# Tokenising 64 images: groups of two row bands of every image in place of groups of eight whole images

### Which function is being tuned?

```python
# x: (64, 3, 224, 224); weight: (191, 769)
ps = p[..., 1:, :].reshape(B, Hp, Wp, Cin * K)            # K = 16 * 16
t_new = jnp.sqrt(jnp.sum(pt * pt, axis=-1, keepdims=True) - (K - 1) * C)
feat = jnp.concatenate([t_new, ps], axis=-1)
z = jnp.einsum('bhwf,of->bhwo', feat, weight) + bias
zt = jnp.sqrt(jnp.sum(z * z, axis=-1, keepdims=True) + C)
out = jnp.concatenate([zt, z], axis=-1).reshape(B, Hp * Wp, EMBED)
...
h = jnp.concatenate([h, txt], axis=1)                     # then attention, then experts
```

### What does the change do?

A group becomes two row bands of all 64 images, 128 partitions, and there are 7 groups of 14 columns. The odd group count puts the last group after the loops of pairs. Tiles with a partition per band (`R`) grow from 112 to 128, and the token and pixel views put the band ahead of the image.

```diff
--- before.py
+++ after.py
@@ -95,14 +95,14 @@
     B, Cin, HW, _ = x.shape
     P16 = 16
     NP = HW // P16
-    IMG = 8
-    R = IMG * NP
-    G = B // IMG
+    BANDS = 2
+    R = BANDS * B
+    G = NP // BANDS
     ROW = P16 * HW
     E = tok_w.shape[1] + 1
     CH = Cin * 2
     LOADED = 8 * Cin
-    assert R <= 128 and G % 2 == 0 and G >= 4 and P16 * P16 == 256
+    assert R <= 128 and NP % BANDS == 0 and G % 2 == 1 and G >= 5 and P16 * P16 == 256
     ident = sb_const["ident"]
 
     def sb(name, shape, dt=F32):
@@ -152,9 +152,9 @@
                          ).then_inc(weights_in, 16)
 
             def load_group(g, p):
-                images = x[bass.ds(g * IMG, IMG)].rearrange("i c (hp f) w -> c hp i (f w)", f=P16)
                 for c in range(Cin):
-                    sp.dma_start(pix[p][:, c, :], images[c]).then_inc(pix_in[p], 16)
+                    bands = x[:, c].rearrange("i (hp f) w -> hp i (f w)", f=P16)[bass.ds(g * BANDS, BANDS)]
+                    sp.dma_start(pix[p][:, c, :], bands).then_inc(pix_in[p], 16)
 
             load_group(0, 0)
             load_group(1, 1)
@@ -164,6 +164,9 @@
                     sp.wait_ge(gathered, (g - 1) * NP)
                     sp.wait_ge(sq_done, (g - 1) * NP)
                     load_group(g, p)
+            sp.wait_ge(gathered, (G - 2) * NP)
+            sp.wait_ge(sq_done, (G - 2) * NP)
+            load_group(G - 1, 0)
 
         @block.tensor
         def _(pe):
@@ -209,6 +212,7 @@
             with pe.Fori(1, G // 2) as pair:
                 group(2 * pair, 0, False)
                 group(2 * pair + 1, 1, False)
+            group(G - 1, 0, False)
 
         @block.vector
         def _(dve):
@@ -255,11 +259,10 @@
             gather(0, 0, 0)
             group(0, 0, True, False)
             group(1, 1, False, False)
-            with dve.Fori(1, G // 2 - 1) as pair:
+            with dve.Fori(1, G // 2) as pair:
                 group(2 * pair, 0, False, False)
                 group(2 * pair + 1, 1, False, False)
-            group(G - 2, 0, False, False)
-            group(G - 1, 1, False, True)
+            group(G - 1, 0, False, True)
 
         @block.scalar
         def _(act):
@@ -305,7 +308,7 @@
                 act.wait_ge(zsq_done, (g + 1) * NP)
                 nc.scalar.activation(tok[p][:, :, 0], ssz[p][:], ACT.Sqrt, bias=1.0).then_inc(zt_done, 1)
                 act.wait_ge(zt_done, g + 1)
-                rows = tokens[bass.ds(g * IMG, IMG)].rearrange("i (hp wp) e -> hp i (wp e)", wp=NP)
+                rows = tokens.rearrange("i (hp wp) e -> hp i (wp e)", wp=NP)[bass.ds(g * BANDS, BANDS)]
                 act.dma_start(rows, tok[p][:].rearrange("r w e -> r (w e)")).then_inc(stored[p], 16)
 
             act.wait_ge(pix_in[0], 2 * LOADED)
@@ -314,13 +317,12 @@
             time_features(0, 0)
             group(0, 0, True, False)
             group(1, 1, False, False)
-            with act.Fori(1, G // 2 - 1) as pair:
+            with act.Fori(1, G // 2) as pair:
                 group(2 * pair, 0, False, False)
                 group(2 * pair + 1, 1, False, False)
-            group(G - 2, 0, False, False)
-            group(G - 1, 1, False, True)
+            group(G - 1, 0, False, True)
             for p in range(2):
-                act.wait_ge(stored[p], 8 * G)
+                act.wait_ge(stored[p], 16 * len(range(p, G, 2)))
 
 
 def attend(nc, ctx, sems, sb_const, tokens, txt, w_qk, b_qk, w_v, b_v, scale, w_proj, b_proj, mixed):
```

### Where does the old version spend its time?

How to read it: one execution, slowest core, us unless ns; L and a number is a source line. 1 busy time by engine, 2 the same in 40 slices (tenths; PEclk the granted TensorE clock), 3 DMA queues, 4 the chain that set the end, 5 groups by cost and what they waited for, 6 DMA issues and landing times. The chain is left out here.

```text
span 4355.5 us, 93258 instructions
## 1 busy us (share of the span) xinstructions
PE 3766.8 (86%) x30047; PEld 3271.0 (75%) x30047; DVE 2909.4 (67%) x6422; ACT 2130.8 (49%) x3646; POOL 1956.7 (45%) x1929
## 2 busy tenths in 40 slices
PE   5995888888888888888888885999899999999998
PEld 5894676777667777777776754888888888888887
DVE  3554655555655566666555546888888888888886
ACT  4662444444444444544444444555455555555554
POOL 0002544444544455554444422555455545554555
PEclk9997877877988788888777776999999999999999
DMA  6542544444544445454444422000000000000000
GB/s 151 144 134 51 61 60 54 54 54 54 69 56 54 54 57 68 54 67 58 54 54 56 57 32 62 17 17 16 16 16 16 16 16 16 16 19 13 19 13 13
DMA packets 273205, 208.14 MB, mean 48 GB/s; under 512 B 25360, under 2 KB 269296, under 8 KB 269296
## 3 DMA queue, kind: packets, MB, share of 16 engines
q1 hardware_dynamic: 271872, 194.14, 29.8%
q10 hardware_dynamic: 1008, 9.63, 0.7%
HBM read 85.87 MB, written 36.47 MB: 28 GB/s over the span
## 5 line engine op out<-in xcount | busy, mean ns | idle before, releaser
L934 DVE TENSOR_REDUCE a_mx<-a_sm 96x3 f32<-96x819 f32 x768 | 770.9, 1004 | 796.9 <-PE a_sm L731 774.8
L795 ACT ACTIVATE a_p<-a_st 96x819 f32<-96x819 f32 x768 | 652.8, 850 | 862.6 <-PE a_st L728 858.6
L1241 POOL TENSOR_TENSOR m_zl<-m_z,m_z_top 128x448 fp32r<-128x448 f32 x312 | 465.2, 1491 | 733.3 <-DVE m_z_top L40 733.3
L1294 PE MATMUL m_hid<-m_x_st,m_down_st 128*128 128x448 f32 x3120 | 699.8, 370 | 0.0
L728 PE MATMUL a_st<-a_qst,a_kst 98*96 98x273 bf16 x2304 | 489.4, 330 | 225.8 <-DMA a_qst<-a_mlo 132.1
L728 PE MATMUL a_sm<-a_kst,a_qst 96*96 96x273 bf16 x2304 | 574.0, 329 | 52.1 <-DVE a_mx L934 27.8
L1294 PEld LDWEIGHTS m_hid<-m_x_st,m_down_st 128*128 128x128 f32 x3120 | 568.1, 190 | 40.9
L1374 ACT CAST m_zh<-m_z_top 128x896 fp32r<-128x896 f32 x312 | 294.4, 944 | 578.6 <-DVE m_z_top L40 578.6
L1136 PE MATMUL m_up_ps<-m_up_low,m_zh 128*112 128x192 f32 x2496 | 466.8, 269 | 73.9 <-POOL m_zl L1241 72.5
L728 PEld LDWEIGHTS a_st<-a_qst,a_kst 98*96 98x96 bf16 x2304 | 288.7, 146 | 289.4 <-issue 203.8
L728 PEld LDWEIGHTS a_sm<-a_kst,a_qst 96*96 96x96 bf16 x2304 | 328.3, 143 | 206.6 <-DVE a_mx L934 116.6
(11 more groups left out here) (147 smaller groups left out, 6518.7 us busy)
## 6 DMA issues: line engine op xcount, KB each, us to landing
a_qst<-a_parts SPq DMA_DIRECT2D x384, 102.4 KB, 4.5
a_kst<-a_parts SPq DMA_DIRECT2D x384, 102.4 KB, 5.3
t_pix<-x SPq DMA_DIRECT2D x24, 1568.0 KB
m_h<-mixed_scratch SPq DMA_DIRECT2D x39, 336.0 KB, 3.3
out<-m_y SPq DMA_DIRECT2D x39, 336.0 KB, 2.9
tokens_scratch<-t_tok ACTq DMA_DIRECT2D x8, 1176.0 KB
a_hf<-tokens_scratch SPq DMA_DIRECT2D x64, 144.0 KB
a_hr<-tokens_scratch SPq DMA_DIRECT2D x64, 144.0 KB
```

Source lines behind the costliest of these rows:

```text
L795: nc.scalar.activation(prob[h // HG][:, h % HG], st[0:96, :, 0:NT], ACT.Exp).then_inc(exp_done, 1)
L934: nc.vector.tensor_reduce(mx[:, :, h], sm[0:96, :, 0:NT], AX.X, ALU.max).then_inc(max_done, 1)
L1241: nc.gpsimd.tensor_tensor(z_low[e % 2][:, 1, :], z[e % 2][:, 1, :], z_top[e % 2][:, 1, :], ALU.subtract).then_inc(z_low_rest, 1)
L1294: last = pe.matmul(o, left[:, i, :], right[:, j, :], start=(i == 0), stop=(i == NL - 1))
```

### What were the times without the change?

| what | before |
|---|---|
| time, median of 3 runs (lowest to highest) | 4330.97 us (4306.4 to 4346.76) |
| the profiled execution: time, span | 4357.2 us, 4355.5 us |
| TensorE matmul busy in the span | 3766.8 us (86%) |
| VectorE, ScalarE busy | 2909.4 us (67%), 2130.8 us (49%) |
| granted TensorE clock, mean of the span | 0.887 |
| loads of pixels | 24 of 1568.0 KB |
| stores of tokens | 8 of 1176.0 KB |

### Faster or slower?

Run time went up by 14.7%.

| what | before | after |
|---|---|---|
| time, median of 6 runs each | 4349.03 us | 4975.84 us |
| ratio to before, 95% interval | | 1.1467 (1.1403 to 1.1531) |
| span of the profiled execution | 4355.5 us | 4965.1 us |
| tokenise: from the start to the next stage's first transfer | 373.3 us | 1022.6 us |
| attend: from there to the experts' first weighted sum | 2311.1 us | 2268.2 us |

The kernel became 15% slower, about 627 us. Runs more than 1.5% above the fastest of their kernel count as slow and are left out of the ratios, which therefore differ a little from the quotients of the medians (here 1.144). In the two profiled executions tokenise grew by 649 us, more than the whole loss. Attend, whose code is unchanged, took 43 us less, and the experts 3 us more.

What follows compares the result with a forecast made beforehand. The prediction took TensorE to set the pace in tokenise, the only stage affected. Its terms, -39 + 6 + 4 + 1 + 8 = -20 us, gave 4311 us, range 4284 to 4338.

Steps and rivals of the forecast that it cites:

- the fourth term of the sum: Tokenise, loads beneath a group: at 177 GB/s, 3.9 us more in up to five groups; 8 us added, 19 at worst.
- The first load: Start of tokenise: the load grows by a seventh, so 29.3 us of waiting become up to 33.5, 4 us added.
- The last store: End of tokenise: 8.5 us to the next stage, a seventh more is 1 us added.
- The rival named for a slower time: Tokenise loads: queue a third slower, 10 us more for each of five, about 4361 us; slower by over 1% had 0.07.
- The columns saved: Tokenise: 14 of the 112 columns removed at 2.80 us each, 39 us saved, all on the path.
- 39 less 6: Tokenise: 39 us saved by removed columns, less 6 us as transposes stream 128 columns in place of 112.

### Why was the prediction wrong?

The main cause: the change made the band, now 2 of them, the outermost dimension of the loads and stores of tokenise, where there were 14. The loads then ran on 2 of the 16 DMA engines and at 53 GB/s, where they had run on 14 and at 188 GB/s, and a stage that TensorE had bounded became one that waits for pixels. With nothing but the order of dimensions swapped, image ahead of band, the same groups took 4268.33 us, 0.977 of before; with the kernel before made to load two images at a time it took 4944 us, in one run. The Trainium skill, "DMA: Bandwidth & Descriptors", in the section "Why a DMA increments its semaphore by 16 and not by 1", has the number of engines as the largest up to 16 that divides the slowest dimension of both sides. By that rule it is 14 for 14 and 112 partitions, 2 for 2 and 128, and 16 for 64 and 128; the shares of 0.88, 0.13 and 1.00 in the traces agree.

Step by step:

- The step that failed is the fourth term of the sum, the loads that run beneath a group. It took the rate of before, 177 GB/s, as that of the queue, and let only the bytes grow by a seventh: 8 us in all, 19 at worst. In the changed kernel ScalarE waited 580.6 us for pixels after the first ones, against 4.4 us between 90 and 330 us before. The rate belonged to the shape of the transfer. The engines' busy share stood beside the rate in the row that was read, 0.80 over the first 33.6 us, and in a stretch of loads alone it was 0.88, 14 sixteenths; the diff moved the 14.
- The first load, put at 4 us more, cost 78 (pixels at 111.6 us, not 33.6). The last store, put at 1 us more, cost 19.5 (28.0 us, not 8.5). Both are the same mistake: a seventh more bytes, on a seventh of the engines.
- The rival named for a slower time was that reading two bands from each of 64 images runs a third slower. The loads were three and a half times slower (53 against 188 GB/s), and not by their addresses: with each load cut into one per band the same addresses were read at 216 GB/s.
- The columns saved were sized about right. With the image put outermost, so that the loads ran on all engines, the time from the first to the last column's tokens fell from 310.3 to 268.6 us, 41.7, where 39 less 6 was forecast (up to 4 of them are waits for pixels that went too). A column without waits does get longer, 2.60 us against 2.53. In the changed kernel itself only 24 us of this gain show. From the first pixels to the last store it took 883.1 us (111.6 to 994.7), 302.5 of them outside the waits; before it was 331.2 (33.6 to 364.8), 326.7 outside. In the pauses TensorE was granted a clock of 0.50, and the 12 matmuls of the first column after each of the six took 3.70 to 4.16 us, not 2.12: 11 us in all, most of what is missing.

The four parts, 78 for the first load, 576 for the waits, 19.5 for the last store and -24 for what was saved outside the waits, make 649 us, which is the growth of tokenise in the traces. The 43 us less in attend work against it: the granted clock there was 0.78 to 0.87 in the stretches of the profiled execution after, and 0.77 to 0.84 before. Why is open. Attend was shorter in the traces of the changed kernel and of its two variants (2268 to 2283 us; 2311 before) and longer in the kernel before with loads of two images (2366), one execution each, and runs of the kernel before themselves went from 4316.53 us at a clock of 0.898 to 4380.9 at 0.883. In the same way, of the 95 us that the same groups with the image outermost gain on the kernel before, only 56 are tokenise's by the traces (373.3 to 317.2); most of the rest lies in attend.

### What carries over to other kernels?

When a diff reorders the dimensions of a transfer's view, read the outermost one on both sides before anything else (two that lie at one even distance may count as one, see below), and compare the DMA busy share in a stretch of loads alone with sixteenths: 0.88 is 14 engines and 0.13 is 2, and a low share with waits for data can be a transfer on few engines rather than an idle queue. A rate from the trace may be carried to a changed transfer only when its outermost dimensions stay as they are. Here the same bytes moved at 427 GB/s in place of 53 once images stood ahead of bands.

### What did the runs show of the hardware?

- The rate per busy engine has two levels in the loads of these traces. It was about 27 GB/s with 2 engines (53 GB/s) and with 16 on transfers to 128 partitions (427), but 13.5 with 16 engines on transfers to 64 partitions (216) and 13.4 with 14 on 112 (188); the busy share doesn't tell one from the other. The Trainium skill, "SBUF — State Buffer", in the section "Door 1: The DMA port swizzle (why `[64,N]` ≈ `[32,N]`)", has the bandwidth follow from how many of 16 ports the partitions reach, and partitions 0 to 63, or 64 to 127, reach half of them. The half rate on 64 partitions agrees; no run here tells ports from other causes, and the half rate on 112 partitions stays open.
- The outermost dimension as the program writes it is not always the one that counts. In the kernel before with loads of two images, the stores' view had 8 images outermost and 14 bands next; a window within the last store:

```profile
903.00:905.00 2.00, 0.00 (x0) 0.00 (x0) 0.00 (x0) 0.00 (x0) 0.00 (x0) 0.50 0.90 323
```

A share of 0.90 is over 14 engines, not 8. The 112 rows of this store lie at one even distance in memory, so that the two dimensions can be taken as one of 112; in none of tokenise's other loads and stores with two such dimensions do they. That this is the reason is an inference which no run tests.
- A pause costs more than its length. A window of the changed kernel within a wait for pixels (the clock is the third number from the end), and its timeline at the end of another wait, first column and next:

```profile
600.00:640.00 40.00, 0.00 (x0) 0.00 (x0) 0.00 (x0) 0.00 (x0) 0.00 (x0) 0.50 0.13 53
```

```profile
217.51 4.08 PE L199 MATMUL t_prod<-t_w,t_pixT 128*128 128x191 f32 x12 [66.60 <-issue]
...
222.08 2.12 PE L199 MATMUL t_prod<-t_w,t_pixT 128*128 128x191 f32 x12
```

TensorE did nothing and its granted clock was 0.50, the lower of its two levels (1.2 of 2.4 GHz); the column after the wait took 4.08 us for the 12 matmuls that the next one did in 2.12. An idle TensorE is not always at the lower level: before its first work, from 10 to 110 us, it was granted 1.00.
